# The expert tiles' second product as three rounded passes, with both operands split into a high and a low part

## The diff under test

`w2` is held twice: `w2_hi`, rounded to the F32R type by ScalarE, and `w2_lo`, the rest, formed by VectorE in place of the loaded weights. Per tile, ScalarE's relu writes `hidT` rounded to F32R, and VectorE forms the rest, `hidT_lo` = max(psHT, 0) - `hidT`. The second product becomes hi x hi + hi x lo + lo x hi: twelve matmuls of F32R in place of four of f32. The load of `b1r` waits until attention's output products are done, and TensorE begins the tiles after all eight `w2_lo` are there.

```diff
-        w2 = sb("w2", [P, E, FC, D])
+        w2_lo = sb("w2_lo", [P, E, FC, D], F32R)
+        w2_hi = sb("w2_hi", [P, E, FC, D], F32R)
...
-        hidT = sb("hidT", [P, FC, P])
+        hidT = sb("hidT", [P, FC, P], F32R)
+        hidT_lo = sb("hidT_lo", [P, FC, P], F32R)
...
@@ sync
             for e in range(E):
-                sp.dma_start(w2[:, e, :, :], w2T[e].rearrange("(c p) n -> p c n", p=P)).then_inc(w_late_in, 16)
+                sp.dma_start(w2_lo[:, e, :, :].bitcast(F32), w2T[e].rearrange("(c p) n -> p c n", p=P)).then_inc(w2_in, 16)
+            sp.wait_ge(out_full, 2 * BATCH)
@@ scalar
-            weights_turned(GROUPS - 1)
+            act.wait_ge(w2_in, 16 * E)
+            act.wait_ge(out_full, 2 * BATCH)
+            for e in range(E):
+                nc.scalar.copy(w2_hi[:, e, :, :], w2_lo[:, e, :, :].bitcast(F32)).then_inc(w2_hi_ok, 1)
+                if e == 2:
+                    weights_turned(GROUPS - 1)
...
             def tile_relu(j):
                 act.wait_ge(c_ht, j + 1)
                 need(act, c_f2, j)
+                need(act, c_ht_lo, j)
                 nc.scalar.activation(hidT[:].rearrange("p f n -> p (f n)"), psHT[:], ACT.Relu).then_inc(c_ht_sb, 1)
@@ vector
+            def low_weights(e):
+                dve.wait_ge(w2_hi_ok, e + 1)
+                nc.vector.tensor_tensor(w2_lo[:, e, :, :], w2_lo[:, e, :, :].bitcast(F32), w2_hi[:, e, :, :].bitcast(F32),
+                                        ALU.subtract).then_inc(w2_lo_ok, 1)
...
             tables()
+            for e in range(E // 2):
+                low_weights(e)
             for j in range(2):
                 add_shared(last_group, j)
+            for e in range(E // 2, E):
+                low_weights(e)
...
+            def low_hidden(j):
+                dve.wait_ge(c_ht_sb, j + 1)
+                nc.vector.scalar_tensor_tensor(hidT_lo[:].rearrange("p f n -> p (f n)"), psHT[:], 0.0,
+                                               hidT[:].rearrange("p f n -> p (f n)").bitcast(F32), ALU.max, ALU.subtract
+                                               ).then_inc(c_ht_lo, 1)
...
             with dve.Fori(3, TILES - 2, 2) as j:
                 for i in range(2):
+                    low_hidden(dve.snap(j + i - 1))
                     weigh_tile(dve.snap(j + i + 1), i)
                     hidden_tile(dve.snap(j + i + 1))
                     result_tile(dve.snap(j + i - 1), i)
-            for j in range(TILES - 2, TILES):
-                result_tile(j, j % 2)
+            low_hidden(TILES - 2)
+            result_tile(TILES - 2, 0)
+            low_hidden(TILES - 1)
+            result_tile(TILES - 1, 1)
@@ tensor
             def tile_turn(j):
                 pe.wait_ge(c_hid, j + 1)
                 need(pe, c_ht_sb, j)
+                need(pe, c_ht_lo, j)
...
             def tile_second(j):
                 e = expert_of(j)
                 pe.wait_ge(c_ht_sb, j + 1)
+                pe.wait_ge(c_ht_lo, j + 1)
                 need(pe, c_y, j)
                 for f in range(FC):
-                    last = nc.tensor.matmul(psY[:, 0:D], hidT[:, f, :], w2[:, bass.ds(e, 1), f, :].rearrange("p a d -> p (a d)"),
-                                            start=(f == 0), stop=(f == FC - 1))
+                    hi, lo = (w_[:, bass.ds(e, 1), f, :].rearrange("p a d -> p (a d)") for w_ in (w2_hi, w2_lo))
+                    nc.tensor.matmul(psY[:, 0:D], hidT[:, f, :], hi, start=(f == 0), stop=False)
+                    nc.tensor.matmul(psY[:, 0:D], hidT[:, f, :], lo, start=False, stop=False)
+                    last = nc.tensor.matmul(psY[:, 0:D], hidT_lo[:, f, :], hi, start=False, stop=(f == FC - 1))
                 last.then_inc(c_f2, 1)
 
             pe.wait_ge(tables_ok, 2)
-            pe.wait_ge(w_late_in, 16 * (2 * E + 1))
+            pe.wait_ge(w_late_in, 16 * (E + 1))
             pe.wait_ge(acc_ok, 2 * GROUPS)
+            pe.wait_ge(w2_lo_ok, E)
```

More of the change, by code:

```diff
@@ L243, in flamingo_layer @@
         xs_in, added = [sem(f"xs_in{i}") for i in range(2)], [sem(f"added{i}") for i in range(2)]
-        c_xt, c_xt_sb, c_f1, c_hid, c_ht, c_ht_sb, c_f2, c_y, c_home, c_mark = (
+        c_xt, c_xt_sb, c_f1, c_hid, c_ht, c_ht_sb, c_f2, c_y, c_home, c_mark, c_ht_lo = (
             sem("c_xt"), sem("c_xt_sb"), sem("c_f1"), sem("c_hid"), sem("c_ht"), sem("c_ht_sb"), sem("c_f2"), sem("c_y"),
-            sem("c_home"), sem("c_mark"))
+            sem("c_home"), sem("c_mark"), sem("c_ht_lo"))
+        w2_in, w2_hi_ok, w2_lo_ok = sem("w2_in"), sem("w2_hi_ok"), sem("w2_lo_ok")
         w_pick, w_sum, h_out = sem("w_pick"), sem("w_sum"), sem("h_out")
@@ L996, in _ @@
             dve.wait_ge(tables_ok, 2)
-            dve.wait_ge(w_late_in, 16 * (2 * E + 1))
+            dve.wait_ge(w_late_in, 16 * (E + 1))
             for j in range(2):
@@ L1000, in _ @@
                 hidden_tile(j)
+            low_hidden(0)
             weigh_tile(2, 0)
@@ L1003, in _ @@
             result_tile(0, 0, True)
+            low_hidden(1)
             weigh_tile(3, 1)
```

## The program it belongs to

```python
# x: 8 x 512 tokens of 256 f32; 8 experts, hidden size 512, each token goes to its 2 best experts
x = x + tanh(g_xattn) * cross_attention(layernorm(x), ctx)
xf = layernorm(x).reshape(4096, 256)
scores = softmax(xf @ gate_w.T)
topk_w, topk_idx = top_k(scores, 2)                    # weights made to sum to 1
h  = relu(einsum('td,efd->tef', xf, w1) + b1)          # first product, 256 -> 512
eo = einsum('tef,egf->teg', h, w2) + b2                # second product, 512 -> 256
y  = einsum('te,teg->tg', comb, eo) + relu(xf @ ws1.T + bs1) @ ws2.T + bs2
x  = x + tanh(g_ffn) * y
```

## Baseline

| | us |
|---|---|
| median of 3 runs | 1667.53 (1663.25 to 1670.21) |
| the profiled execution | 1665.56 |
| span of its trace | 1663.5 |
| TensorE busy in the span | 1569.2 (94%) |
| VectorE busy | 856.8 (52%) |
| ScalarE busy | 725.0 (44%) |
| GpSimd busy | 284.1 (17%) |
| mean granted clock of TensorE | 0.988 |

### One profiled run, no edit

The page is one execution under the profiler, slowest core; times in us unless marked ns, Lnnn a source line. Parts: engine busy times, 40 slices in busy tenths (PEclk is TensorE's granted clock), DMA queues, the critical chain, the costliest instruction groups (busy, mean ns, idle before and its releaser), DMA issues.

```text
span 1663.5 us, 22966 instructions
## 1 busy us (share of the span) xinstructions
PE 1569.2 (94%) x5656; PEld 1042.8 (63%) x5657; DVE 856.8 (52%) x1953; ACT 725.0 (44%) x1190; POOL 284.1 (17%) x306
## 2 busy tenths in 40 slices
PE   3999999999999999999999999999999679999997
PEld 2666666666666656665665666666666447777765
DVE  4567466546644664456456636663663334444443
ACT  3465545445544564456345635554453112222221
POOL 3000000200020002000200110020002224444444
PEclk9999999999999999999999999999999789999999
DMA  4000000100010001000100010010001823333432
GB/s 117 14 13 13 26 13 13 40 25 13 13 38 25 13 13 38 25 13 13 64 13 0 22 54 13 0 35 29 1 1 47 283 87 62 62 65 62 64 63 33
DMA packets 50752, 63.99 MB, mean 38 GB/s; under 512 B 15641, under 2 KB 40354, under 8 KB 50594
## 3 DMA queue, kind: packets, MB, share of 16 engines
q1 hardware_dynamic: 36002, 45.47, 9.1%
q0 software_dynamic: 13440, 16.96, 6.0%
q10 hardware_dynamic: 1280, 1.19, 0.3%
HBM read 40.18 MB, written 24.32 MB: 39 GB/s over the span
## 4 chain that ended last, share of the span: by engine, by line
PE 80%; issue 8%; ACT 5%; DVE 4%; POOL 1%; DMA 1%; ACTq 0%; POOLq 0%; SPq 0%; DVEq 0%
PE bank L1111 18%; PE bank L1267 8%; PE psMS L1077 8%; PE bank L1283 7%; PE bank L1099 6%; PE bank L1100 5%; PE bank L1154 4%; PE bank L1086 3%; PE bank L1040 3%; PE bank L1165 3%; ACT k L511 2%; PE bank L1275 2%; ACT probs L542 1%; PE bank L1051 1%; PE bank L1259 1%
## 5 line engine op out<-in xcount | busy, mean ns | idle before, releaser
L1111 PE MATMUL bank<-probs,v 128*128 128x512 f32 x1024 | 521.8, 591 | 0.0
L542 ACT ACTIVATE probs<-bank 128x512 f32<-128x512 f32 x512 | 297.5, 597 | 350.3 <-PE bank L1100 344.4
L713 DVE TENSOR_REDUCE mhalf<-psMS 128x1 f32<-128x512 f32 x512 | 330.0, 686 | 194.8 <-PE psMS L1077 192.2
L1099 PE MATMUL bank<-q,k 128*128 128x512 f32 x512 | 275.9, 539 | 4.4 <-ACT probs L542 1.0
L1077 PE MATMUL psMS<-k,q 128*128 128x512 f32 x512 | 265.7, 597 | 2.2 <-DVE mhalf L713 1.2
L1077 PEld LDWEIGHTS psMS<-k,q 128*128 128x128 f32 x512 | 157.8, 309 | 104.2 <-issue 41.7
L1111 PEld LDWEIGHTS bank<-probs,v 128*128 128x128 f32 x1024 | 192.6, 188 | 45.1 <-issue 1.4
L1100 PE MATMUL bank<-q,k 128*128 128x512 f32 x512 | 201.6, 394 | 0.0
L702 DVE TENSOR_TENSOR k<-bank,k 64x512 fp32r<-64x512 f32 x128 | 88.1, 688 | 138.4 <-ACT k L511 138.0
L511 ACT CAST k<-bank 64x1024 fp32r<-64x1024 f32 x128 | 128.8, 1006 | 56.3 <-PE bank L1055 54.7
L1099 PEld LDWEIGHTS bank<-q,k 128*128 128x128 f32 x512 | 97.0, 189 | 80.4 <-issue 47.3
(11 more groups left out here) (175 smaller groups left out, 1718.6 us busy)
## 6 DMA issues: line engine op xcount, KB each, us to landing
xs<-slots_dram SPq DMA_DIRECT2D x72, 130.5 KB, 2.1
ctx_raw<-in_ctxT SPq DMA_DIRECT2D x8, 512.0 KB, 3.6
xin<-in_x SPq DMA_DIRECT2D x8, 512.0 KB, 4.1
x<-in_x SPq DMA_DIRECT2D x8, 512.0 KB, 3.4
out<-x SPq DMA_DIRECT2D x8, 512.0 KB, 2.6
w<-in_w1T SPq DMA_DIRECT2D x8, 512.0 KB, 8.1
w<-in_w2T SPq DMA_DIRECT2D x8, 512.0 KB, 9.5
ctx_raw<-in_ctxT SPq DMA_DIRECT2D x14, 256.0 KB, 3.9
```

The costliest lines, as they stand in the source:

```text
L542: nc.scalar.activation(probs[:, s % NP, :], psS[s % 2][:], ACT.Exp, scale=SCALE).then_inc(exp_done, 1)
L713: nc.vector.reduce_max(mhalf[:, h % 2, half, t:t + 1], psMS[:, 512 * half:512 * half + 512], AX.X).then_inc(mx_done, 1)
L1099: nc.tensor.matmul(psS[s % 2][:], k[:, 0, cols], q[:, 0, :], start=True, stop=False)
L1111: nc.tensor.matmul(psO[h % 2][:], v_and_ones, probs[:, s % NP, :], start=(c == 0), stop=(c == CC - 1)).then_inc(pv_done, 1)
```

## Measured

Run time went up by 1.7%.

The changed kernel takes 1694.26 us (median of 4 runs, 1693.29 to 1695.40) against 1667.62 us before: 26.6 us slower, a ratio of 1.0166 with a 95% interval of 1.0148 to 1.0184. The span of the profiled execution is 1691.4 us against 1663.5.

The account below looks back on a forecast made before the run. TensorE, working without a gap, was taken to set the expert stage's end; 21 us saved over 72 tiles, less 5 us for start and drain, gave 16 us less: 1651 us, range 1637 to 1664.

Parts of the forecast that it names:

- The passes: Second product in each tile: twelve rounded 256-column passes at 0.12 us each, 1.44 us a tile in place of 1.73.
- The rival by which a pass would be bound by its weight load of 0.19 us: Second product: twelve passes take 2.28 us, 0.55 us more a tile, time about 1712 us; chance of slower 0.11.
- The saving of 21 us in the tiles: Second product on TensorE in the expert stage: 0.29 us saved a tile, 21 us over 72 tiles.
- it works without a gap: TensorE in the expert stage: it sets the end, without gaps, one tile taking 4.10 us at the full clock.
- The subtraction: VectorE after relu in each tile: 128x512, about 0.7 us, just fitting before the next turning, which waits for it.
- a small wait may come back in every second tile: At the turning, which waits for VectorE's subtraction: a possible small wait every second tile, no size given.
- Start and drain: Expert stage's ends: 4 us for added subtractions and copies at the start, 1 us for relu, subtraction, product in sequence.

## Afterwards

### Why the prediction was wrong

**The main cause.** TensorE's own stream of instructions no longer hides behind its products. For each tile TensorE loads the expert's index twice and works out the weights' addresses from it. Before, with four f32 products of 1.73 us together, TensorE showed no gap, so that work was hidden (no run takes it out of the kernel before). Twelve rounded passes last 1.43 us and bring more addresses to work out, and the load for the second product stands in the stream behind a wait that the change made later: the turning of the hidden values, a transpose on TensorE, now waits for VectorE's subtraction too. Before, 1.51 us lay between relu's end, which the turning waited for, and the second product. After, the subtraction takes 0.69 us of that; between 1380 and 1630 us of the changed kernel's trace the second product never starts less than 1.12 us after the subtraction's end, in half of the tiles it starts at that distance, with a gap before it, and with the load moved ahead of the wait it comes down to 0.72 us. With the index loaded once, ahead of all tiles (so that every tile used one expert's weights), the changed kernel took 1648.5 us in place of 1694.3 and a tile 3.81 us in place of 4.48, without a gap. With no instruction taken away, and the load for the second product only moved ahead of that wait, it took 1670.4 us: 23.8 of the 26.6 us lost came back.

**The passes: right.** A pass was forecast at 0.12 us, from half the 0.235 us of a 512-column pass, and takes 0.12 us. The rival by which a pass would be bound by its weight load of 0.19 us, for 1712 us, didn't come: the loads still take 0.19 us each but overlap, one starting every 0.12 us (two in a row began at 1420.77 and 1420.89 us).

```profile
L1317 PE MATMUL bank<-w_hi,hidT 128*128 x256 | 78.0, 305 | 2.9
L1319 PE MATMUL bank<-w_hi,hidT_lo 128*128 x256 | 72.0, 281 | 0.0
...
L1318 PEld LDWEIGHTS bank<-w_lo,hidT 128*128 128x128 f32 x256 | 48.5, 189 | 0.0
...
L1008 DVE SCALAR_TENSOR_TENSOR hidT_lo<-bank,hidT 128x512 fp32r<-128x512 f32 x64 | 44.3, 692 | 6.5
```

These are groups of the changed kernel between 1375 and 1660 us: busy us, mean ns of one, idle before. The mean of a pass, 0.28 us and more, is its modelled length and not its cost; that is read from start to start.

**The saving of 21 us in the tiles: wrong, and this is the step that failed.** Twelve passes of 0.12 us in place of 1.73 us were to save 0.29 us in each tile. The prediction took TensorE's "it works without a gap" as a property of the stage and put shorter products in. It held only while the products were long enough to cover the stream's own work. The tiles' 71 steps became 23.2 us longer. Without loads and address arithmetic they became 19.8 us shorter than before, close to the forecast saving: the array's side of the sum was sized well, and some 43 us in which TensorE stands for its own stream were left out.

**The subtraction: sized right, its effect misread.** It takes 0.69 us as forecast, and on TensorE's path as the prediction drew it, it just fits: with the loads out of the tiles it ends 0.37 us before the turning starts and costs nothing that the trace shows. Yet without the subtraction and the waits for it, and with the loads in place, the kernel took 1668.1 us (a single run), 26 us less. The subtraction makes TensorE's stream stand at the turning's wait; the index load behind it and the addresses start later by that, and so, in every second tile, does the loop's branch (this last is argued from the order in the stream). The prediction's "a small wait may come back in every second tile" named the right place without a reason for it, and the wrong cause and size: the gaps come to 1.3 us in two tiles.

The Trainium skill, in Perfetto Trace Analysis, section Sequencer Loop, says that a sequencer reads one instruction after the other, pushes an engine's instructions into a queue and carries out control instructions itself. The runs agree with that as far as they go: moving one register load ahead of a wait, with nothing else changed, was worth 23.8 us.

**Start and drain: about right in size, the start in part by another path.** 4 and 1 us were forecast, 3.5 and 1.2 us measured between the two traces. TensorE's wait before the first tile is hardly longer: 5.4 us for the rows became 5.6 us for the last four low parts of the weights. It begins later: the shared expert's last products, ahead of it, waited 2.7 us in place of 0.8 for the router's weights, which ScalarE copied behind three parts of `w2_hi`, and the first of them then took 3.3 us in place of 1.9, in a stretch (1335.5 to 1340 us) with a granted clock of 0.62, where it had been 1.00. The start isn't known better than to some us: from the product that ranks the last tokens to the first turning of rows it was 18.4 us before and 22.2 us after, and 22.2 to 24.6 us in the six other traces of this change, in which at most one index load differs up to there.

**What stays open.** The trace doesn't show the load or the arithmetic themselves, so their own lengths aren't measured. Put back alone, the loads (their values unused) cost 17.8 us and the arithmetic 0.5 us over the 71 steps, both together 43.0: how the rest is shared between more addresses, the arithmetic's waiting for the load and the branch isn't settled. A loop over four tiles, with half as many branches, gave 1688.5 us, 5.8 us less, and 9.3 us less over the 71 steps; so the branches take part, and how much all of them cost is open. With the load moved ahead, a gap of 0.3 us before the first product is left in every second tile. Moving both loads of a tile ahead wasn't tried.

### What to carry to other kernels

An engine that is busy all the time in a profile may still have instructions beside its counted work (register loads, address arithmetic, branches) that fit under it with little to spare; before shortening its work, count them per step, since they come out as gaps ended by "issue" once the work is shorter than they are. In a stream that is taken in order, put the load of a value that a later product needs ahead of any wait for another engine: here that alone was worth 23.8 us. If a change adds a wait to an engine, look at what stands behind that wait in its stream, and not only at the product that it guards.

### What was not expected of the hardware

Two register loads per tile, whose values nothing used, lengthened a tile from 3.84 to 4.09 us on average. And a rounded pass of 256 columns costs 0.12 us, half that of 512 columns, even where its weight load takes 0.19 us, which the prediction held possible to be the bound: twelve of them with twelve loads took 1.44 us with the expert's index loaded once.
